# A cross-attention kernel: cn turned by 32x32 blocks on VectorE and placed by on-chip transfers

**Trace summary.** The page is one execution under the profiler, slowest core; times in us unless marked ns, Lnnn a source line. Parts: engine busy times, 40 slices in busy tenths (PEclk is TensorE's granted clock), DMA queues, the critical chain, the costliest instruction groups (busy, mean ns, idle before and its releaser), DMA issues.

```text
span 273.8 us, 7661 instructions
## 1 busy us (share of the span) xinstructions
PE 266.1 (97%) x2254; PEld 260.8 (95%) x2254; DVE 229.8 (84%) x766; ACT 215.3 (79%) x596; POOL 190.4 (70%) x424
## 2 busy tenths in 40 slices
PE   7799999999999999999999999999999999999995
PEld 7687899999999999999999999999999999999985
DVE  3776889888898889888988898888989898866784
ACT  2667898889888888889888888898888888896841
POOL 1589598777778777777787777777787777772330
PEclk9999999999999999999999999999999999999999
DMA  6963220344343232333332223433332221111104
GB/s 184 324 202 102 78 80 20 97 116 120 115 115 97 61 110 78 115 115 115 115 107 87 75 89 102 115 115 115 113 105 84 83 76 38 41 41 40 40 2 153
DMA packets 36882, 27.22 MB, mean 99 GB/s; under 512 B 2305, under 2 KB 36865, under 8 KB 36866
## 3 DMA queue, kind: packets, MB, share of 16 engines
q1 hardware_dynamic: 36866, 27.03, 33.0%
HBM read 18.63 MB, written 8.39 MB: 99 GB/s over the span
## 4 chain that ended last, share of the span: by engine, by line
PE 85%; POOL 4%; issue 3%; DVE 2%; ACT 2%; DMA 2%; SPq 1%; DVEq 0%; POOLq 0%; ACTq 0%
PE bank_s L854 10%; PE bank_ac L893 9%; PE bank_y L928 5%; PE bank_u L913 5%; PE bank_u L908 5%; PE bank_y L924 5%; PE bank_f L829 5%; PE bank_y L923 5%; PE bank_f L841 5%; PE bank_u L909 5%; PE bank_f L828 5%; PE bank_cT L878 5%; PE bank_pT L790 5%; PE bank_xT L867 5%; PE bank_ac L811 5%
## 5 line engine op out<-in xcount | busy, mean ns | idle before, releaser
L349 POOL TENSOR_TENSOR attn<-exps,inv_sum 128x512 f32<-128x512 f32 x31 | 32.2, 1040 | 38.7 <-DVE inv_sum L587 38.6
L342 POOL TENSOR_SCALAR cn<-raw,in_rstd,in_offset 128x128 f32<-128x128 f32 x128 | 56.2, 452 | 0.4
L435 ACT ACTIVATE exps<-bank_s,neg_max 128x128 f32<-128x128 f32 x128 | 45.1, 372 | 1.1 <-DVE neg_max L571 1.1
L308 POOL TENSOR_TENSOR in_rstd<-in_var_eps,minus_half 128x6 f32<-128x6 f32 x32 | 42.3, 1322 | 2.5
L401 ACT ACTIVATE yT_hi<-bank_ac 128x512 fp32r<-128x512 f32 x28 | 16.7, 598 | 32.9 <-PE bank_ac L811 32.9
L422 ACT ACTIVATE xn<-x_all,in_offset,in_rstd 128x256 f32 (+1 forms) x64 | 35.4, 614 | 2.9 <-POOL in_offset L312 2.9
L449 ACT ACTIVATE yn<-y,y_offset,y_rstd 128x256 f32<-128x256 f32 x63 | 35.1, 623 | 1.9 <-POOL y_offset L312 1.9
L908 PE MATMUL bank_u<-xT_hi,m_hi 128*128 128x256 f32 x128 | 35.8, 302 | 0.0
L854 PE MATMUL bank_s<-cT,uT 128*128 128x128 f32 x256 | 33.9, 276 | 0.0
L893 PE MATMUL bank_ac<-attnT,cn 128*128 128x128 f32 x256 | 33.9, 276 | 0.0
L923 PE MATMUL bank_y<-o_hi,acT_hi 128*128 128x256 f32 x126 | 32.7, 282 | 0.2 <-ACT acT_hi L429 0.2
(11 more groups left out here) (150 smaller groups left out, 771.8 us busy)
## 6 DMA issues: line engine op xcount, KB each, us to landing
x_all<-in_x SPq DMA_DIRECT2D x32, 256.0 KB, 2.9
out<-result SPq DMA_DIRECT2D x31, 256.0 KB, 2.2
raw<-in_ctx SPq DMA_DIRECT2D x32, 128.0 KB, 2.8
raw<-in_fside SPq DMA_DIRECT2D x32, 128.0 KB, 3.0
wq<-in_Wq SPq DMA_DIRECT2D x2, 256.0 KB, 3.2
wkv<-in_Wkv SPq DMA_DIRECT2D x2, 256.0 KB, 5.2
wo<-in_Wo SPq DMA_DIRECT2D x1, 512.0 KB, 5.8
wf<-in_fc_W SPq DMA_DIRECT2D x1, 256.0 KB, 5.9
```

Source lines behind the costliest of these rows:

```text
L308: pool.tensor_tensor(rstd, var_eps, minus_half[:, 0:rows], ALU.pow).then_inc(rstd_done, 1)
L342: last = pool.tensor_scalar(cn[:, r, a, b, :], raw[:, r, a, b, :], in_rstd[:, w, i:i + 1], in_offset[:, w, i:i + 1], ALU.mult, ALU.add)
L435: last = act.activation(exps[:, w, i, :], bank_s[:, i * P:(i + 1) * P], ACT.Exp, bias=neg_max[:, w, i:i + 1], accum_out=exp_sum[:, w, i:i ...
```

**Timings so far.**

| What | Value |
|---|---|
| profiled execution | 275.55 us, of it 273.8 us span |
| TensorE busy over the span | 266.1 us (97%), granted clock 0.999 |
| VectorE, ScalarE, GpSimd busy | 229.8 (84%), 215.3 (79%), 190.4 us (70%) |
| from 125 to 157 us (32 us): TensorE, VectorE, ScalarE, GpSimd busy | 32.00, 28.51, 26.90, 24.57 us |
| VectorE pass over 128x512 (result, acT_lo) | 0.69 us each |
| VectorE aggregation of y (two instructions, at 147.28 us) | 0.24 us |
| VectorE statistics of y | 0.42 us each, two a pair |
| GpSimd cn, four instructions; attn | 1.74; 1.04 us |
| a transfer's issue on the queue | 0.38 to 0.42 us, starts 0.48 to 0.68 us apart |
| transfers' packets, share of the 16 engines' time | 33% |

**Reference program.**

```python
def _ln(x, g, b):
    mu = jnp.mean(x, axis=-1, keepdims=True)
    var = jnp.var(x, axis=-1, keepdims=True)
    return (x - mu) * jax.lax.rsqrt(var + EPS) * g + b

def _cma(x1, x2, ...):
    x1n, x2n = _ln(x1, ln1_g, ln1_b), _ln(x2, ln2_g, ln2_b)
    q, k, v = x1n @ Wq + bq, x2n @ Wk + bk, x2n @ Wv + bv        # E = 256
    attn = softmax(einsum('bqe,bke->bqk', q, k) * scale)
    return einsum('bqk,bke->bqe', attn, v) @ Wo + bo

output = _cma(text, audio, a_...) + _cma(text, video, v_...) + text
residual = output
return _ln(output, ln_g, ln_b) @ fc_W + fc_b + residual
```

**Change tried.** From pair 6 on cn isn't turned on TensorE. VectorE turns all four 128x128 blocks of a pair by one instruction that transposes each 32x32 block within its own 32 partitions (`turn_c`, four pairs ahead); for every two pairs, 16 on-chip transfers of 32 partitions x 1 KB each put the 32-row stripes where they belong (`mix`), and the scores read `mixed`. cn has a ring of 8 instead of 4, the work ahead (loads, statistics, norms) starts two pairs earlier, so that some early periods handle two pairs, and the loops run eight periods a round. The statistics of two rows are taken by one BN_STATS over their interleaved elements (its even and odd halves), read as a sum of squares, and GpSimd multiplies the power by the root of the count; BN_AGGR is left for the last y alone. The exponentials and the results use the space of weights that are no longer needed.

```diff
 RING = 4
+LOOP = 8
+TURNED_ON_PE = 6
 
 
...
-        cn = sb("cn", [P, RING, 2, 2, P])
+        cn = sb("cn", [P, LOOP, 2, 2, P])
+        turned = sb("turned", [P, 2, 4, 2, 4, 32])
+        mixed = sb("mixed", [P, 2, 4, 2, 4, 32])
         y = sb("y", [P, RING, 2, DT])
-        in_bn = sb("in_bn", [P, 2, 6, 6])
-        in_mv = sb("in_mv", [P, 2, 6, 2])
+        in_bn = sb("in_bn", [P, 2, 3, 2, 3])
         in_var_eps = sb("in_var_eps", [P, 2, 6])
-        in_rstd = sb("in_rstd", [P, 2, 6])
+        in_power = sb("in_power", [P, 2, 6])
+        in_rstd = sb("in_rstd", [P, RING, 6])
         in_mean_rstd = sb("in_mean_rstd", [P, 2, 6])
-        in_offset = sb("in_offset", [P, 2, 6])
-        y_bn = sb("y_bn", [P, 2, 2, 6])
-        y_mv = sb("y_mv", [P, 2, 2, 2])
+        in_offset = sb("in_offset", [P, RING, 6])
...
-            rounds = (PAIRS - ahead - first) // RING
-            after = first + rounds * RING
+            rounds = 0 if unrolled else (PAIRS - ahead - first) // LOOP
+            after = first + rounds * LOOP
             for t in range(-ahead, first):
                 before.get(t, lambda: None)()
                 period(t, t)
-            with eng.Fori(first, after - RING + 1, RING) as base:
-                for j in range(RING):
-                    period(base + j, first + j)
+            if rounds:
+                with eng.Fori(first, after - LOOP + 1, LOOP) as base:
+                    for j in range(LOOP):
+                        period(base + j, first + j)
             for t in range(after, PAIRS + behind):
                 period(t, t)
 
+
...
+        def pairs_at(t, s, early, lag):
+
+            if isinstance(t, int) and t < 4:
+                return [(p, p) for p in early.get(t, ())]
+            return [(t + lag, s + lag)] if is_pair(t + lag) else []
+
+        def mixes(p, s):
+
+            return 64 * p - (128 if s // 2 % 2 else 256)
...
+            LOADED_EARLY = {-5: (0,), -4: (1,), -3: (2,), -2: (3,), -1: (4,), 0: (5, 6), 1: (7,), 2: (8, 9), 3: (10,)}
...
-                if is_pair(t + 5):
-                    load(t + 5, s + 5)
+                if is_pair(t + 2) and s % 2 == 0 and s >= TURNED_ON_PE - 2:
+                    mix(t + 2, s + 2)
+                for p, at in pairs_at(t, s, LOADED_EARLY, 7):
+                    load(p, at)
+
+            def mix(p, s):
+
+                sp.wait_ge(turned_ready, p + 2 - TURNED_ON_PE)
+                sp.wait_ge(s_done, p - 2)
+                for i in range(4):
+                    for j in range(4):
+                        sp.dma_start(mixed[32 * j:32 * j + 32, s // 2 % 2, i, :, :, :].rearrange("p q m c -> p (q m c)"),
+                                     turned[32 * i:32 * i + 32, s // 2 % 2, j, :, :, :].rearrange("p q m c -> p (q m c)")
+                                     ).then_inc(mixed_in[s // 2 % 2], 16)
...
-            def norm_scalars(p, mv, mv_done, var_eps, var_done, rstd, rstd_done, prod, prod_done, offset, ready):
-
-                pool.wait_ge(mv_done, p + 1)
-                rows = var_eps.shape[1]
-                pool.tensor_tensor(var_eps, mv[:, :, 1], eps[:, 0:rows], ALU.add).then_inc(var_done, 1)
+            def norm_scalars(p, squares, mean, counts_eps, counts_root, var_eps, var_done, power, power_done,
+                             rstd, rstd_done, prod, prod_done, offset, ready):
+
+                rows = offset.shape[1]
+                pool.tensor_tensor(var_eps, squares, counts_eps, ALU.add).then_inc(var_done, 1)
                 pool.wait_ge(var_done, p + 1)
-                pool.tensor_tensor(rstd, var_eps, minus_half[:, 0:rows], ALU.pow).then_inc(rstd_done, 1)
+                pool.tensor_tensor(power, var_eps, minus_half[:, 0:rows], ALU.pow).then_inc(power_done, 1)
+                pool.wait_ge(power_done, p + 1)
+                pool.tensor_tensor(rstd, power, counts_root, ALU.mult).then_inc(rstd_done, 1)
                 pool.wait_ge(rstd_done, p + 1)
-                pool.tensor_tensor(prod, mv[:, :, 0], rstd, ALU.mult).then_inc(prod_done, 1)
+                pool.tensor_tensor(prod, mean, rstd, ALU.mult).then_inc(prod_done, 1)
                 pool.wait_ge(prod_done, p + 1)
                 pool.tensor_tensor(offset, one[:, 0:rows], prod, ALU.subtract).then_inc(ready, 1)
...
+            def in_norm_scalars(p, s):
+
+                w, r = s % 2, s % RING
+                wait_pairs(pool, xn_ready, p - 3)
+                pool.wait_ge(in_bn_done, p + 1)
+                stats = in_bn[:, w].rearrange("p i b s -> p (i b) s")
+                norm_scalars(p, stats[:, :, 2], stats[:, :, 1], counts_eps[:, :], counts_root[:, :], in_var_eps[:, w],
+                             in_var_done, in_power[:, w], in_power_done, in_rstd[:, r], in_rstd_done,
+                             in_mean_rstd[:, w], in_prod_done, in_offset[:, r], in_norm_ready)
+                pool.wait_ge(in_norm_ready, p + 1)
+                wait_pairs(pool, ac_done, p - 7)
...
+            def normalise_c(s):
+                r = s % RING
+                for a in range(2):
+                    for b in range(2):
+                        i = 2 + 2 * a + b
+                        last = pool.tensor_scalar(cn[:, s % LOOP, a, b, :], raw[:, r, a, b, :],
+                                                  in_rstd[:, r, i:i + 1], in_offset[:, r, i:i + 1], ALU.mult, ALU.add)
+                last.then_inc(cn_ready, 1)
+
+            NORMED_EARLY = {-2: (0,), -1: (1,), 0: (2,), 1: (3, 4), 2: (5, 6), 3: (7,)}
...
             def period(t, s):
-                if is_pair(t + 2):
-                    p, w = t + 2, s % 2
-                    wait_pairs(pool, xn_ready, p - 1)
-                    in_norm_scalars(p, w)
-
-                    pool.wait_ge(in_norm_ready, p + 1)
-                    wait_pairs(pool, ac_done, p - 3)
-
+                pairs = pairs_at(t, s, NORMED_EARLY, 4)
+                for p, at in pairs[:1]:
+                    in_norm_scalars(p, at)
                 if is_pair(t - 2):
                     y_norm_scalars(t - 2, s % 2)
-                if is_pair(t + 2):
-                    w, r = s % 2, (s + 2) % RING
-                    for a in range(2):
-                        for b in range(2):
-                            i = 2 + 2 * a + b
-                            last = pool.tensor_scalar(cn[:, r, a, b, :], raw[:, r, a, b, :], in_rstd[:, w, i:i + 1],
-                                                      in_offset[:, w, i:i + 1], ALU.mult, ALU.add)
-                    last.then_inc(cn_ready, 1)
+                for p, at in pairs[:1]:
+                    normalise_c(at)
                 if is_pair(t) and not is_last(t):
                     w = s % 2
                     pool.wait_ge(inv_ready, t + 1)
@@ -349,7 +399,11 @@
                     pool.tensor_tensor(attn[:, w], exps[:, w], inv_sum[:, w].unsqueeze(2).to_broadcast([P, 4, P]),
                                        ALU.mult).then_inc(attn_ready, 1)
 
-            run_periods(pool, period, 2, 2)
+                for p, at in pairs[1:]:
+                    in_norm_scalars(p, at)
+                    normalise_c(at)
+
+            run_periods(pool, period, 2, 4, skip=2)
...
-                if is_pair(t + 1):
+                if isinstance(t, int) and 0 <= t + 1 < TURNED_ON_PE:
                     take_cT(t, v)
...
+            def turn_c(p, s):
+                dve.wait_ge(cn_ready, p + 1)
+                dve.transpose(turned[:, s // 2 % 2, :, s % 2, :, :].rearrange("p j m c -> p m j c"),
+                              cn[:, s % LOOP].rearrange("p a b (j c) -> p (a b) j c", c=32)).then_inc(turned_ready, 1)
+
+            def x_stats(p, s):
+                dve.wait_ge(loaded[s % RING], 12 * (p - s % RING) + 48)
+                wait_pairs(dve, in_norm_ready, p - 1)
+                dve.bn_stats(in_bn[:, s % 2, 0].rearrange("p b s -> p (b s)"),
+                             x_all[:, bass.ds(p, 1), :, :].rearrange("p o b d -> p d (o b)"))
+
+            def raw_stats(s):
+                for a in range(2):
+                    last = dve.bn_stats(in_bn[:, s % 2, 1 + a].rearrange("p b s -> p (b s)"),
+                                        raw[:, s % RING, a, :, :].rearrange("p b d -> p d b"))
+                last.then_inc(in_bn_done, 1)
...
             def y_stats(p, s):
                 dve.wait_ge(y_ready, p + 1)
-                for b in range(2):
-                    last = dve.bn_stats(y_bn[:, s % 2, b, :], y[:, s % RING, b, :])
-                last.then_inc(y_bn_done, 1)
+                wait_pairs(dve, y_norm_ready, p - 1)
+                dve.bn_stats(y_bn[:, s % 2].rearrange("p b s -> p (b s)"),
+                             y[:, s % RING].rearrange("p b d -> p d b")).then_inc(y_bn_done, 1)
 
...
-                if is_pair(t + 3):
-                    dve.wait_ge(loaded[(s + 3) % RING], 12 * (t + 3 - (s + 3) % RING) + 48)
-                    for b in range(2):
```

(143 more changed lines are left out.)

5 lines of the change are left out of this document (removed).

**Outcome.** The kernel now needs 1.6% more time.

The changed kernel takes 279.27 us (median of four executions, 278.05 to 281.02) against 274.99 us of the kernel before on the same chip; the ratio is 1.016, with a 95% interval of 1.0102 to 1.0219. It is slower by some 4 us. The execution that was profiled took 281.02 us, the longest of the four; the profiled one of the kernel before took 275.55 us.

What follows compares the result with a forecast made beforehand. The prediction took TensorE to bound the kernel, busy throughout the steady stretch. From 274.95 us it took off 11.2 for the transposes and added 3.6 for jitter and the start: 267.3 us, between 262.5 and 274.5.

Steps and rivals of the forecast that it cites:

- 1 us for the start, where GpSimd and VectorE handle two extra pairs early: At the start of the kernel, two extra pairs handled early on GpSimd and VectorE were allowed to cost 1 us.
- GpSimd's slack: GpSimd idles 1.29 us in an old period; two added multiplies of 0.20 us, with gaps, leave about 0.3 us.
- The removed transposes as worth 0.43 us each, 11.2 us in all: On TensorE, four transposes of cn take 0.43 us a pair; removing them for 26 of 32 pairs saves 11.2 us.
- 0.1 us a pair, 2.6 us, for jitter: In the steady periods, part of the gain was counted as lost to jitter: 0.1 us a pair, 2.6 us.
- The queue that issues 24 transfers in 13 us of 14.7: The queue must issue 24 transfers in two pairs, by estimate 13 us of the 14.7 available.
- the ten that the forecast says: GpSimd, VectorE and the queue were all said to sit within ten per cent of the new period, about 7.33 us.
- VectorE near 6.8 us a pair: VectorE loses aggregations, 0.48 and some 0.24 us a pair, gains a turn of 0.69 us, and stays near 6.8 us.
- the interleaved statistics running half again as long as the strongest way to slower: VectorE's statistics, 2.7 us a pair, run half again as long: 8.1 us a pair, near 285 us; slower overall 0.15.

**Why the prediction was wrong.**

The forecast was 267.3 us, faster; measured were 279.27 us, slower by 1.6%. A period below is the time from the start of one pair's context product (attention with cn) on TensorE to the start of the next pair's. The profiled execution (281.02 us) is 13.7 us above the forecast: 9.85 of them lie in the periods of pairs 1 and 2, at the start, and 4.2 in the 26 periods after them (0.3 us came back elsewhere).

The main cause is the start. To have cn ready two pairs earlier, GpSimd handles two extra pairs in two early periods, 4.25 us each, and it had hardly any slack there: in the kernel before it idled 0.22 and 0.34 us in these periods. After the change it works without a pause from 29 to 55 us, its attention multiplies come 11.2 us apart instead of 6.6 and 6.8, and the two periods take 25.56 us instead of 14.71. With these two pairs' norm work moved to VectorE (their power left out, a multiplication in its place) the periods took 18.70 us and the kernel 274.06 us, faster than before by 0.4%. That alone turns the sign. Moving only the turn for which VectorE waited left GpSimd's 11.2 us as they were and the kernel at 278.41 us.

- **1 us for the start, where GpSimd and VectorE handle two extra pairs early.** This is the step that failed. The forecast counted GpSimd's slack rightly for the steady periods, 1.29 us in an old one and some 0.3 in a new one (0.20 to 0.36 measured with the three losses taken out), but it didn't read the early periods, and it didn't set the 8.5 us of extra work against their slack. Measured were 10.85 us in the profiled execution: 4.08 came back with the norm work moved to VectorE, 3.99 stayed with VectorE doing it, and 2.78 came from the clock. TensorE's granted clock was 0.50 (1.2 GHz) from 47 to 53 us, having fallen in a wait of 3.67 us that ended at 47.25 us, and the second period took 10.55 us; with the same start but a granted clock of 1.00 there (a run that changes the order of work only from period 6 on) it took 7.77 us.
- **The removed transposes as worth 0.43 us each, 11.2 us in all.** Right as a size. With the three losses (the extra work at the start, an uncovered copy, late loads) taken out, two of them by leaving work out, the 26 steady periods took 11.09 us less than before, and the kernel 267.75 us.
- **0.1 us a pair, 2.6 us, for jitter.** Mis-sized, and not jitter: the 26 periods gained 4.40 us, not 8.6. The transposes had covered ScalarE's copy of the turned attention and VectorE's low part of yT; without them the way from the scores to u takes 0.17 us longer in each period (0.07 up to the context product, 0.10 behind its start). With the attention turned ahead of xT, and VectorE's turn ahead of its sum for y, both parts went (0.89 and 0.81 us again), the median period fell from 7.52 to 7.36 us and the 26 periods took 4.65 us less.
- **The queue that issues 24 transfers in 13 us of 14.7.** Too low, and 13 of 14.7 is 12% of room, not within the ten that the forecast says. The price came from loads that issue in some 0.4 us, 0.5 to 0.7 from start to start; an on-chip transfer of 32 KB took 0.59 us (median of 208), and with the extra norm work on VectorE and the new order 24 issues took 16.27 us. Loads arrived late, VectorE waited for them, and two steady periods were 8.31 and 8.75 us long; with four of the 16 transfers left they were gone. The Trainium skill, page "Perfetto Trace Analysis", section "Optimizing DMA Performance", lists the issuing engine's sequencer, solid with slices, as a limit of its own beside the DMA engines; this trace agrees, with the DMA engines at a 46% share meanwhile.
- **VectorE near 6.8 us a pair, and the interleaved statistics running half again as long as the strongest way to slower.** The first is right (the forecast's own terms add up to 6.9). VectorE was busy 27.92 of 32 us, at 7.52 us a pair some 6.6 us; the statistics of 512 interleaved elements took 0.69 to 0.71 us and the turn 0.69. The feared way to slower didn't occur; the kernel became slower by another way.

What stays open: with the extra pairs on VectorE the first two periods still take 18.70 us against 14.71; TensorE waits for VectorE there (1.8 us for yT_lo, 1.4 for xT_lo), but no run took that work away entirely. Why executions of the kernel with the attention turned first spread over 5 us stays open too.

**What to carry to other kernels.**

Work that is moved ahead must be paid once, when the lead is built up, by the engine that does it; set the whole of it against that engine's slack in those few periods, not against its slack over the kernel. When work is taken off the engine that sets the pace, look at what ran beside it: a copy that had been hidden can become the next wait, and a change of order may hide it again. Price the issuing queue by the start-to-start time of the kind of transfer that is added, over the new, shorter period.

**What the runs showed of the hardware.**

- A 32x32 block transpose of 128x512 float32 on VectorE took 0.69 us, as an elementwise pass of that size. It turned each block within its own 32 partitions, and placing the stripes took 16 transfers for two pairs, 10.0 to 10.9 us of issue. The Trainium skill, page "VectorE: DVE Perf Modes", section "The three transpose paths", says the same of its reach (blocks of 32x32, not one transpose of 128x128).
- One BN_STATS over two interleaved rows took 0.43 us for 256 elements and 0.69 us for 512, with a stride between neighbours of 1 KB for x; two separate ones had taken 0.28 and 0.41 us each.
- Issue times on the queue vary: after the change one load of raw took 2.64 us to issue (it stands ahead of the period of 8.31 us) and another 1.25 us, where most take 0.47.
- In the profiled execution the granted clock was 0.50 (1.2 GHz) from 47 to 53 us, after TensorE had been busy only 9.76 us of the 15 from 30 to 45 us; in the profiled execution with another order from period 6 on, the same hole was not followed by a fall. The ten executions of that kernel spread from 273.45 to 278.84 us, at mean granted clocks of 0.982 to 1.000, and the two shortest have the highest, 0.998 and 1.000; the kernel before spreads by about 1 us.
